# Float32 score matmuls on quarters of TensorE's rows, masked q and k, and an FP4 rounding constant from an ACT square, in a two-layer decoder on eight cores

**Profile.** One profiled execution on the slowest core, in us unless ns is written; L12 is line 12 of the kernel. 1 busy time (PEld: TensorE's weight loads), 2 busy tenths in 40 slices (PEclk: granted clock), 3 DMA queues, 4 the chain that ended last, 5 costly groups with the idle time before them and its releaser, 6 DMA issues.

```text
span 189.9 us, 3373 instructions; the slowest of 8 cores (183.9 to 189.9 us)
## 1 busy us (share of the span) xinstructions
PE 146.7 (77%) x1080; PEld 107.3 (56%) x1080; DVE 141.3 (74%) x450; ACT 107.1 (56%) x280; POOL 77.6 (41%) x119
## 2 busy tenths in 40 slices
PE   0046899985976999999999999978764468765483
PEld 0035687673653567677776878757553235344372
DVE  3548879675796796985436607749999998999991
ACT  5465287687520057776795779999870263322211
POOL 8658518679020000001213402241633757788610
PEclk9999999999696699999999999999978586999969
DMA  5998004569779100000000000000000000000003
GB/s 71 205 224 290 0 0 156 116 165 299 190 181 240 23 7 12 5 7 3 0 3 0 2 0 3 0 0 2 0 3 0 0 0 0 2 0 0 0 3 112
DMA packets 14498, 11.04 MB, mean 58 GB/s; under 512 B 1616, under 2 KB 13680, under 8 KB 14480
## 3 DMA queue, kind: packets, MB, share of 16 engines
q1 hardware_dynamic: 14480, 10.82, 22.1%
HBM read 6.95 MB, written 3.74 MB: 56 GB/s over the span
## 4 chain that ended last, share of the span: by engine, by line
PE 41%; DVE 35%; DMA 8%; ACT 4%; POOL 4%; issue 4%; SPq 3%; DVEq 0%
DMA x<-in_x 5%; PE bank L662 4%; PE bank L643 4%; PE bank L707 4%; PE bank L647 4%; PE bank L622 4%; DVE nm L1002 4%; DVE wide L1077 3%; PE bank L626 3%; DVE n_st L255 3%; DMA q<-s_q 3%; POOL n_rs L271 2%; DVE q L323 2%; DVE k L333 2%; DVE q L329 2%
## 5 line engine op out<-in xcount | busy, mean ns | idle before, releaser
L271 POOL TENSOR_TENSOR n_rs<-n_ve,neg_half 128x2 f32<-128x2 f32 x28 | 20.1, 725 | 64.0 <-DVE n_ve L266 61.3
L1002 DVE TENSOR_REDUCE nm<-bank 128x4 f32<-128x480 f32 x32 | 19.9, 653 | 7.5 <-PE bank L626 6.5
L281 ACT ACTIVATE xn<-x,n_nb,n_rs 128x128 f32<-128x128 f32 x40 | 17.5, 489 | 12.4 <-DVE n_nb L275 12.4
L1325 ACT ACTIVATE probs<-bank 120x512 f32<-120x512 f32 x32 | 17.6, 600 | 8.4 <-PE bank L647 8.4
L622 PE MATMUL bank<-pen,identb 128*128 128x480 bf16 x32 | 14.3, 448 | 4.4 <-DVE nm L1002 2.8
L824 PE MATMUL bank<-guT,xT 128*128 128x352 f32 x32 | 13.3, 571 | 3.7 <-ACT xT L1237 3.7
L255 DVE BATCH_NORM_STATS2 n_st<-x 128x6 f32<-128x128 f32 x48 | 11.5, 281 | 5.1 <-DMA x<-in_x 4.8
L626 PE MATMUL bank<-k,q 96*128 96x240 bf16 x64 | 14.4, 314 | 0.0
L1237 ACT COPY xT<-bank 128x256 f32<-128x256 f32 x24 | 8.8, 376 | 7.7 <-PE bank L503 7.7
L958 DVE TENSOR_TENSOR x<-bank,x 128x256 f32<-128x256 f32 x12 | 5.1, 422 | 10.0 <-PE bank L512 6.3
L647 PE MATMUL bank<-q,k 100*128 100x128 bf16 x128 | 12.4, 218 | 0.0
(11 more groups left out here) (226 smaller groups left out, 434.9 us busy)
## 6 DMA issues: line engine op xcount, KB each, us to landing
k<-s_k SPq DMA_DIRECT2D x8, 192.0 KB
q<-s_q SPq DMA_DIRECT2D x4, 384.0 KB, 5.0
s_k<-k SPq DMA_DIRECT2D x2, 384.0 KB, 3.5
s_q<-q SPq DMA_DIRECT2D x4, 192.0 KB, 4.1
all_late<-in_all_late SPq DMA_DIRECT2D x1, 755.0 KB, 11.4
all_rows<-in_all_rows SPq DMA_DIRECT2D x1, 576.0 KB, 9.6
x<-in_x SPq DMA_DIRECT2D x4, 128.0 KB, 5.6
ctx<-in_ctxT SPq DMA_DIRECT2D x1, 512.0 KB, 10.8
```

The lines of the kernel that those rows point to most:

```text
L271: pool.tensor_tensor(self.rs[:, g, :], self.ve[:, g, :], self.half[:], ALU.pow).then_inc(self.rstd_ready, 1)
L281: last = act.activation(out[:, b, :], x[:, b, :], ACT.Identity, bias=self.nb[:, g, b:b + 1], scale=self.rs[:, g, b:b + 1])
L1002: dve.tensor_reduce(nm[:, g, b, :, 2 * i:2 * i + 2].rearrange("p j s -> p s j"), banks.of["peak", u][:, 0:4 * LC].rearrange("p (s j k) -> ...
L1325: act.activation(probs[:, j % 2, 4 * i:4 * i + 4, :].rearrange("p h q -> p (h q)"), banks.of["score", u][0:LC, :], ACT.Exp, scale=float(HD ...
```

**Old kernel.**

| | before |
|---|---|
| median of 3 runs | 190.32 us (189.07 to 192.29) |
| profiled execution, span of its slowest core | 189.9 us |
| spans of the eight cores | 183.9 to 189.9 us |
| PE busy | 146.7 us (77%) |
| DVE busy | 141.3 us (74%) |
| ACT busy | 107.1 us (56%) |
| GpSimd (POOL) busy | 77.6 us (41%) |
| DMA | 11.04 MB; HBM read 6.95 MB, written 3.74 MB |

**Computes.**

```python
def _L0_xattn_ref(q, k, v, mask, ...):            # NH, HD = 16, 8
    Q = split_heads(q @ w_q.T + b_q)
    K = split_heads(k @ w_k.T + b_k)
    V = split_heads(v @ w_v.T + b_v)
    scores = jnp.einsum('bhqd,bhkd->bhqk', Q, K) / np.sqrt(HD)
    scores = jnp.where(mask == 0, jnp.float32(-1000000000.0), scores)
    weights = jax.nn.softmax(scores, axis=-1)
    out = jnp.einsum('bhqk,bhkd->bhqd', weights, V)
    return out.transpose(0, 2, 1, 3).reshape(...) @ w_o.T + b_o

def fp4_quant_dequant(x):                          # blocks of 16 along the last dim
    scale = jnp.maximum(jnp.max(jnp.abs(xb), axis=-1, keepdims=True) / 6.0, 1e-12)
    xn = xb / scale
    idx = jnp.searchsorted(_MID, jnp.abs(xn))      # grid 0, 0.5, 1, 1.5, 2, 3, 4, 6
    return (_GRID[idx] * jnp.sign(xn) * scale).reshape(shape)

gate = fp4_linear(x, w_gate); y = fp4_linear(x, w_up)
h = jax.nn.silu(gate) * y                          # 352 wide
return fp4_linear(h, w_down)
```

**Modification.** The scores are made in float32. A quarter of TensorE's rows (32) holds the four heads of a group; the operand that moves is a copy of k (for `peaks`) or q (for `scores`) in which, for each of the four heads, the other heads' features are multiplied by zero with a column of `own_head`. ACT makes these copies, DVE some of the queries'. The four matmuls of a sequence go to the four quarters of the rows and to four PSUM banks. The splitting, the stores to HBM, the reads back and the zeroing of their target are gone. The penalty and the two terms of the shifts stand together in `bias_pen`, in four rooms that DVE fills with the penalty once, and one matmul of `select` adds both; the shifts are copied within SBUF. In the FP4 rounding ACT squares the scaled value into bfloat16, and the constant is that square plus STEP0, added and taken away within one DVE instruction each; both are now DVE's for x and h. The tables take the same path, with scaling and unscaling on GpSimd. The orders of all engines are new (not shown).

```diff
-TERMS = 6
-PR = 2 * HD * TERMS
+HPG = 4
+U = NH // HPG
+RG = HPG * HD
+ROOMS = 4
...
-MAGIC = 1.5 * 2 ** 22
-BELOW = 1.0 - 2.0 ** -24
+STEP0 = 85.0 * 2 ** 16
+SQUARED = math.sqrt(2.0 ** 22 / 6)
+SIXTH = (1.0 + 2.0 ** -23) / 6
...
-    def binades(self, dve, i, a, m):
-        dve.eng.wait_ge(self.scaled, i + 1)
-        dve.mark(dve.eng.tensor_scalar(m.bitcast(I32), a.bitcast(I32), 0x7F800000, None, ALU.bitwise_and),
-                 self.name, "binades", i)
-
-    def magics(self, dve, i, m):
-
-        dve.eng.wait_ge(*dve.done(self.name, "binades", i))
-        dve.mark(dve.eng.tensor_scalar(m, m, 1.0, MAGIC, ALU.max, ALU.mult), self.name, "magics", i)
+        dve.mark(dve.eng.reciprocal(self.of(self.rs, i, x), self.of(self.sc, i, x)), self.name, "scales", i)
+
+    def scaling(self, pool, i, x, a, dve):
+        pool.wait_ge(*dve.done(self.name, "scales", i))
+        pool.tensor_tensor(blocks(a), x, spread(self.of(self.rs, i, x), QB), ALU.mult).then_inc(self.scaled, 1)
+
+    def squaring(self, act, i, a, m):
+        act.wait_ge(self.scaled, i + 1)
+        act.activation(m, a, ACT.Square, scale=SQUARED).then_inc(self.squared, 1)
 
     def adding(self, dve, i, a, m):
-        dve.eng.wait_ge(*dve.done(self.name, "magics", i))
-        dve.mark(dve.eng.scalar_tensor_tensor(a, a, BELOW, m, ALU.mult, ALU.add), self.name, "added", i)
-
-    def taking(self, pool, i, a, m, dve):
-        pool.wait_ge(*dve.done(self.name, "added", i))
-        pool.tensor_tensor(a, a, m, ALU.subtract).then_inc(self.rounded, 1)
-
-    def taking_late(self, dve, i, a, m):
+
+        dve.eng.wait_ge(self.squared, i + 1)
+        dve.mark(dve.eng.scalar_tensor_tensor(a, m, STEP0, a, ALU.add, ALU.add), self.name, "added", i)
+
+    def taking(self, dve, i, a, m):
+
         dve.eng.wait_ge(*dve.done(self.name, "added", i))
-        dve.mark(dve.eng.tensor_tensor(a, a, m, ALU.subtract), self.name, "rounded", i)
-
-    def unscaling(self, pool, i, a, out, rounded):
-        pool.wait_ge(*rounded)
-        pool.tensor_tensor(out, blocks(a), spread(self.sc[:, i], QB), ALU.mult).then_inc(self.ready, 1)
+        dve.mark(dve.eng.scalar_tensor_tensor(a, m, STEP0, a, ALU.add, ALU.subtract), self.name, "rounded", i)
+
+    def unscaling(self, pool, i, a, out, dve):
+        pool.wait_ge(*dve.done(self.name, "rounded", i))
+        pool.tensor_tensor(out, blocks(a), spread(self.of(self.sc, i, out), QB), ALU.mult).then_inc(self.ready, 1)
 
...
-    kT, k_rest, k3 = sb("kT", [P, H2]), sb("k_rest", [P, H2]), sb("k3", [P, 3, H2], BF16)
-    q3 = sb("q3", [P, 2, 3, W], BF16)
-    NR = PR + 4
-    k6 = sb("k6", [P, G, PAIRS, 2, W], BF16)
-    q6 = sb("q6", [P, G, PAIRS, W], BF16)
-    heads_of, heads_ones = sb("heads_of", [4, 2]), sb("heads_ones", [4, 2, W], BF16)
-    nm = sb("nm", [P, G, GB, 2, PAIRS])
-    nmb = sb("nmb", [P, G, GB, 2, 2, PAIRS], BF16)
+    kT = sb("kT", [P, B * P])
+    k_own, q_own = sb("k_own", [P, HPG, B * P]), sb("q_own", [P, 2, HPG, W])
+    bias_pen = sb("bias_pen", [P, ROOMS, NH, P], BF16)
...
-            def peaks(g, b, i):
-                u = U * (GB * g + b) + i
-                out = banks.take(pe, "peak", u, (maxed, u + 1))
-                if u == 0:
+            def peaks(g, b):
+                j = GB * g + b
+                outs = [banks.take(pe, "peak", U * j + i, (maxed, U * j + i + 1)) for i in range(U)]
+                if j == 0:
                     pe.wait_ge(penT_ready, 1)
-                if b == 0 and i == 0:
-                    pe.wait_ge(q_placed, 16 * (g + 1))
-                    pe.wait_ge(k_placed, 48 * (g + 1))
-                pe.matmul(out[:, 0:4 * LC].rearrange("p (h k) -> p h k", h=4), identb[:],
-                          pen[:].unsqueeze(1).broadcast_to([P, 4, LC]), start=True, stop=False)
-                for t in range(2):
-                    pair = 2 * i + t
-                    last = pe.matmul(out[:, 2 * t * LC:2 * (t + 1) * LC].rearrange("p (h k) -> p h k", h=2),
-                                     q6[0:PR, g, pair, b * L:(b + 1) * L], k6[0:PR, g, pair, :, b * P:b * P + LC],
-                                     start=False, stop=(t == 1))
-                last.then_inc(ranked, 1)
+                if j % (B // 2) == 0:
+                    pe.wait_ge(k_ready[j // (B // 2)], HPG)
+                if b == 0:
+                    pe.wait_ge(qT_ready, g + 1)
+                for out in outs:
+                    pe.matmul(out[:, 0:HPG * LC].rearrange("p (h k) -> p h k", h=HPG), identb,
+                              pen[:].unsqueeze(1).broadcast_to([P, HPG, LC]), start=True, stop=False)
+                for i, out in enumerate(outs):
+                    at = slice(i * RG, (i + 1) * RG)
+                    pe.matmul(out[:, 0:HPG * LC].rearrange("p (h k) -> p h k", h=HPG), one[at, g, b * L:(b + 1) * L],
+                              k_own[at, :, j * P:j * P + LC], start=False, stop=True,
+                              tile_position=(i * RG, 0)).then_inc(ranked, 1)
 
             def turn_shifts(g):
                 out = banks.take(pe, "n", g, (nT_ready, g + 1))
                 pe.wait_ge(shifts_ready, g + 1)
-                pe.matmul(out[0:2 * GB * NH, 0:P], nmb[:, g].rearrange("p b t j s -> p (b t j s)"), identb[:],
+                pe.matmul(out[0:2 * GB * NH, 0:P], nmb[:, g].rearrange("p b t h -> p (b t h)"), identb,
                           start=True, stop=True).then_inc(n_turned, 1)
 
 
-            def scores(g, b, i):
-                u = U * (GB * g + b) + i
-                out = banks.take(pe, "score", u, (exped, u + 1))
-                if b == 0 and i == 0:
-                    pe.wait_ge(n_placed, 16 * GB * (g + 1))
-                pe.matmul(out[:].rearrange("p (h q) -> p h q", h=4), identb[:],
-                          penT[:].unsqueeze(1).broadcast_to([P, 4, P]), start=True, stop=False)
-                for h in range(4 * i, 4 * i + 4):
-                    at = (h % 4) * P
-                    last = pe.matmul(out[:, at:at + P], k6[0:NR, g, h // 2, h % 2, b * P:(b + 1) * P],
-                                     q6[0:NR, g, h // 2, b * L:(b + 1) * L], start=False, stop=(h % 4 == 3))
-                last.then_inc(scored, 1)
+            def scores(g, b):
+                j = GB * g + b
+                outs = [banks.take(pe, "score", U * j + i, (exped, U * j + i + 1)) for i in range(U)]
+                if j == 0:
+                    pe.wait_ge(kT_ready, 2)
+                if b == 0:
+                    pe.wait_ge(q_ready[g], HPG)
+                pe.wait_ge(n_placed[j], 32)
+                for i, out in enumerate(outs):
+                    pe.matmul(out[:], select, bias_pen[:, j % ROOMS, HPG * i:HPG * (i + 1), :].rearrange("p h q -> p (h q)"),
+                              start=True, stop=False)
+                for i, out in enumerate(outs):
+                    at = slice(i * RG, (i + 1) * RG)
+                    pe.matmul(out[:].rearrange("p (h q) -> p h q", h=HPG), kT[at, j * P:(j + 1) * P],
+                              q_own[at, g % 2, :, b * L:(b + 1) * L], start=False, stop=True,
+                              tile_position=(i * RG, 0)).then_inc(scored, 1)
 
...
+            def pen_room(r):
+                dve.wait_ge(penT_ready, 1)
+                dve.tensor_copy(bias_pen[:, r], penT[:].unsqueeze(1).broadcast_to([P, NH, P])).then_inc(pen_spread, 1)
...
-            def key_high(i):
+            def key_copy(i):
                 act.wait_ge(k_made, i + 1)
-                if i > 0:
-                    act.wait_ge(k_left, i)
-                act.activation(kT[:], bank("k", i, H2), ACT.Identity, bias=w["bk"][:, 0:1]).then_inc(kT_ready, 1)
+                act.activation(kT[:, i * H2:(i + 1) * H2], bank("k", i, H2), ACT.Identity,
+                               bias=w["bk"][:, 0:1]).then_inc(kT_ready, 1)
+
+            def key_own(i, h):
                 act.wait_ge(kT_ready, i + 1)
-                if i > 0:
-                    act.wait_ge(k_stored, 48 * i)
-                act.copy(k3[:, 0], kT[:]).then_inc(k_high, 1)
-
-            def key_mid(i):
-                act.wait_ge(k_left, i + 1)
-                act.copy(k3[:, 1], k_rest[:]).then_inc(k_mid, 1)
-
-            def query_high(g):
+                act.activation(k_own[:, h, i * H2:(i + 1) * H2], kT[:, i * H2:(i + 1) * H2], ACT.Copy,
+                               scale=w["own_head"][:, h:h + 1]).then_inc(k_ready[i], 1)
+
+            def query_own(g, h):
                 act.wait_ge(qT_ready, g + 1)
                 if g >= 2:
-                    act.wait_ge(q_stored, 48 * (g - 1))
-                act.copy(q3[:, g % 2, 0], one[:, g]).then_inc(q_high, 1)
-
-            def query_mid(g):
-                act.wait_ge(q_left, g + 1)
-                act.copy(q3[:, g % 2, 1], two[:, g]).then_inc(q_mid, 1)
+                    act.wait_ge(scored, U * GB * (g - 1))
+                act.activation(q_own[:, g % 2, h], one[:, g], ACT.Copy,
```

(112 more changed lines are left out.)

369 lines of the change are left out of this document (166 added, 203 removed).

**After the run.** Faster: a run takes 12.1% less time than it did.

| | before | after |
|---|---|---|
| median | 191.03 us (189.07 to 192.29, 4 runs) | 167.57 us (167.40 to 167.88, 4 runs) |
| ratio | | 0.8795, 95% interval 0.8737 to 0.8852 |
| span of the profiled execution | 189.9 us | 165.6 us |
| PE, DVE, ACT, GpSimd busy | 146.7, 141.3, 107.1, 77.6 us | 138.9, 127.0, 112.4, 62.5 us |
| DMA | 11.04 MB | 4.60 MB |

The account below looks back on a forecast made before the run. The prediction took TensorE to bound the attention (46 to 120 us) and DVE to be busy 35.0 of 40 us in the tail; 190.3 - 9 (attention) - 6 (tail) = 175 us, range 167 to 184.

Parts of the forecast that it names:

- Quarters side by side: Attention on TensorE: four float32 quarter matmuls at once cost 0.86 us for a whole sequence, leaving TensorE's work about the same.
- the strongest way to a slower kernel: Attention: quarters run one after another, 5 us more for each of eight sequences, about 215 us; chance of slower 0.09.
- The losses of the overlap: Attention on TensorE: 2 us added for losses when float32 quarters run side by side.
- The start of the attention: Without splitting, stores and the HBM way back, peaks need only query rows and masked keys: near 37 to 39 us.
- The attention's term: Attention between 46 and 120 us: 8 us head start, less 2 for overlap losses, plus 3 for other work: 9 us.
- the earlier peaks: Start of the attention: the head start of the peaks is worth 8 us.
- other work that fills the time at the low clock: Attention: work of other stages now fills the low-clock part, worth 3 us.
- the change removes the wait for HBM, so the peaks start earlier: Start of the attention: the way through HBM, with its 5.15 us transfer, goes; head start worth 8 us.
- The tail: From 150 us, DVE loses 10.8 us of binades and magics, takes over 4 us of subtractions: net 6.8, counted 6 us.
- the latency of ACT's squares: Tail: ACT's squares add latency to each piece, so the net 6.8 us is counted as 6.

**Why the prediction was right, and where its sum was off.**

**The outcome.** The kernel fell from 191.0 to 167.6 us. The main cause is that TensorE, which bounds the kernel up to the end of the cross-attention, starts on the attention's scores sooner, has hardly a gap from there on, and runs at the full clock: up to the end of the weigh matmuls (weights times values) it took 98.3 us with 78.9 busy and a granted clock of 0.95, and takes 84.4 with 73.1 busy and 1.00. Its first matmuls of the attention, the peaks (the scores for the row maxima), came at 46.1 us and come at 26.8. Second stands the tail, from the first gate matmul of the FP4 feed-forward to the end, where DVE is busy 27.0 of 31.7 us; it took 39.4 us. The new arithmetic in the old orders gives neither: the attention alone then took 225.7 us, the rounding alone 197.2 and both 234.3. The old attention in a new order was not run, so what a better order alone would have given it stays open.

**Quarters side by side: right.** The forecast took it that four float32 matmuls on 32 rows each cost as much as one. Four of 480 columns took 1.02 us after, and four of 512 columns 1.07 to 1.11 us. With each quarter set behind a matmul of all rows, so that none could overlap, one of 480 columns took 1.00 us by itself and the kernel 288.1 us. The forecast named this as the strongest way to a slower kernel (215 us), and it would have been worse than put, since the granted clock then falls to half as well. The losses of the overlap were put a little low, at 2 us: against the 0.86 us of one such matmul, these durations give 8 x (1.02 + 1.09 - 2 x 0.86) = 3.1 us. The Trainium skill, "TensorE: Matmul & The Clock Gate", Part 3, "Measured speedup vs the span model", gives a speedup of 3.07 for four row tiles of 32 rows and 512 columns. The trace agrees with it: a float32 matmul of 512 columns on all rows took 0.86 us, four quarters 1.07 to 1.11, which is 3.1 to 3.2. Against a quarter that stands behind a matmul of all rows it is 4 x 1.00 / 1.02 = 3.9. The overlap alone would not pay for float32: the masked operand also puts the work of a group's four heads into one matmul, with zeros for the other heads.

**The start of the attention: right in direction, too small.** The forecast put the first peaks at 37 to 39 us instead of 46. They came at 26.8 us. It took away the way through HBM and left all that stands in front of it where it was. Before, DVE had the first group's queries ready at 35.5 us, and their peaks came 10.6 us behind, with the splitting, the stores and the read back from HBM in between, while TensorE was busy with other work for 8.3 us; after, they are ready at 26.5 us and the peaks come 0.3 us behind. So 10.3 of the 19.3 us go with the way that fell away, and 9.0 with queries that are there sooner. The new order of TensorE puts the first peaks directly behind the first group's queries, ahead of products of the other groups. That with the old way through HBM this order would have been of no use is argued, not run. And a start 19.3 us earlier is no gain of 19.3 us: 13.6 us of TensorE's work, which stood ahead of the peaks (29.6 us before, 16.0 after), now stands behind their start.

**A step that was missing: the start of the kernel.** The forecast had no term for it. With DVE's old order at the start put back, and the old zeroing of the score operands (four fills by GpSimd, four copies by ACT) as work that nothing reads, the kernel took 173.5 us: undoing the start costs 5.9 us. Order and zeroing are in it together. Before, DVE's statistics of the third pair of sequences, which wait for the load of x, stood ahead of the DVE product that the first matmul waits for (11.95 us; 8.12 after). Some DVE passes also ran slower next to GpSimd's fills. The second step of the phases that lead to the first matmul, a float32 pass with one tensor operand over 64 x 128 elements, took 604 ns before, beside the fills, and 219 ns after, where GpSimd has nothing to do; a pass with two tensor operands beside the fills took 0.28 us, and as much without them. Before:

```profile
4.47 0.60 DVE L880 TENSOR_SCALAR probs<-probs 64x128 f32<-64x128 f32 x1
...
5.65 0.28 DVE L884 SCALAR_TENSOR_TENSOR probs<-probs 64x128 f32<-64x128 f32 x1
```

After:

```profile
3.79 0.22 DVE L859 TENSOR_SCALAR probs<-probs 64x128 f32<-64x128 f32 x1
```

The Trainium skill, "SBUF — State Buffer", "Who interferes with whom", holds that VectorE in a mode that uses two ports contends with GpSimd for a shared pair, which the first to issue keeps for the whole instruction, and that VectorE with two SBUF inputs contends only with a GpSimd instruction that reads SBUF. The rows agree with that, as a fill only writes; which mode the slow pass ran in no run here shows, and none separates this from other causes. From the first peaks to the last weigh TensorE is busy 57.1 of 57.6 us, so what the start loses the end loses.

**The attention's term: about right, in part by luck.** Forecast were 9 us: 8 for the earlier peaks, less 2 for the overlap, plus 3 for other work that fills the time at the low clock. By the stretches the gain up to the last weigh is 13.9 us; less the start (the first peaks came 6.3 us later with it undone) 7.6 us remain. The 13.9 us are 8.1 us less idle time of TensorE and 5.8 us less busy time; between the first peaks and the first scores the granted clock was 0.78 before, and it is 1.00 throughout after. But they belong to the arithmetic and the order together. With the new attention alone in the old order the kernel took 225.7 us, 17% more than before, and with both changes in the old order 234.3 us. With the peaks and the scores in rows, four banks at a time, TensorE and the readers of its banks take turns instead of overlapping: with the new attention alone in the old order the stretch from the first peaks to the first scores took 34.0 us with TensorE busy 20.1, against 23.0 us before, and scores and weigh 45.8 us with 35.5 busy, against 29.2 us before. The first peaks came at 53.1 us, 7.0 later than before. Other banks, so that neighbouring sequences hardly share any, did not help (230.5 us). The step "the change removes the wait for HBM, so the peaks start earlier" thus left out that TensorE had waited only 1.4 us for it: its work in front ended at 44.6 us, and the order had filled the rest. The 8 us that it priced could not come without an order that moves this work.

**The tail: right, somewhat too small.** Forecast were 6 us, measured 7.7 by the stretches. DVE's busy time in the tail fell from 34.5 to 27.0 us, 7.5 us, against 6.8 in the sum; of the 0.8 us that the forecast took off for the latency of ACT's squares nothing shows in the new order. Rounding and order again belong together. From the first gate matmul to the end it took

| | old order | new order |
|---|---|---|
| old rounding | 39.4 us | 42.6 us |
| new rounding | 45.1 us | 31.7 us |

The attention is the old one in the upper left field and the new one in the three others; with the old attention the lower left one is 45.5 us, and with the new attention the upper left one 39.7 us. In the old order the new rounding leaves DVE busy only 30.3 of the 45.1 us. The granted clock is lower where the stretch is longer: 0.88 and 0.81 in the upper row, 0.80 and 0.87 in the lower.

The new rounding with the old attention and tables, and the changed kernel's order from the last norm on, has a tail of 31.8 us, but gains only 1.8% (188.0 us; 95% interval 1.2 to 2.3%), as it loses 3.5 us between the attention and the tail. Put into the old order, with the squares behind ACT's old stages, it lost 4% (197.2 us). Taken out of the changed kernel it costs 13.4 us (181.0 us), an upper bound, as the new order was laid out for it.

**The middle.** The stretch between weigh and the first gate matmul is 2.7 us shorter (52.2 and 49.5 us), at a granted clock of 0.98 instead of 0.93. The forecast had nothing for it, and no run isolates it; by size the clock alone could give it (an estimate, 0.05 x 50 = 2.5 us).

**What stays open.** How the 7.6 us of the attention divide between the missing way through HBM, the clock and the new order can't be said, since the new attention is slower than the old one without its order; and which places of the old order make it 35 us slower than the kernel before (225.7 against 191.0 us) was not separated. The loss stands in all three parts of its attention: 7.0 us up to the first peaks, 11.0 to the first scores and 16.6 to the last weigh. That the stretch terms add up (6.3 + 7.6 + 2.7 + 7.7 = 24.3 us) says where the time went, not that the parts could be had one by one.

**What to carry to other kernels.**

When a change makes units of work larger, here four banks and sixteen heads at a time instead of one bank, price it together with the order of the in-order engines: the same stages took 167.6 us in an order laid out for them and 234.3 us in the old one. Read from the trace how long the bounding engine really waited for what is removed (1.4 us here, not the 5 us of the transfer), and look for what its new order can bring forward; and sum a forecast of such a change by stretches from the start of the kernel, for a few microseconds won before the bounding engine begins go through to the end.

**What was not expected of the hardware.**

- Four float32 matmuls on four row quarters took 1.02 us for 480 columns, with the four matmuls of all rows ahead of them; one alone, right behind a matmul of all rows, took 1.00 us.
- With the quarters one by one TensorE's granted clock fell from 1.00 to 0.50 (1.2 of 2.4 GHz) between 29 and 30 us, while TensorE had been busy without a gap since 26.7 us, and was 0.50 over 58 to 66 us, busy 8.00 of 8.00 us. Right ahead of the fall stood two float32 matmuls of one quarter, each behind one of all rows that takes about 0.3 us. In the changed kernel, with the same work four quarters at a time, it stayed at 1.00 to the end of the attention.
- A float32 DVE pass of 64 x 128 elements with one tensor operand took 604 ns beside a GpSimd fill and 219 ns without; one with two tensor operands took 0.28 us in both cases.
